# Two-layer graph network with experts: a batch's norm, gates and lists move into the next step's turns

### What is the reference?

```python
def _L1_gnn_ref(x, W, W_root, bias, edge_index, edge_type):
    src, dst = (edge_index[0], edge_index[1])
    seg = dst * r + edge_type
    sums = jax.ops.segment_sum(x[src], seg, num_segments=n * r)
    cnt = jax.ops.segment_sum(jnp.ones_like(src, dtype=x.dtype), seg, num_segments=n * r)
    mean = (sums / jnp.maximum(cnt, 1.0)[:, None]).reshape(n, r, fin)
    out = jnp.einsum('nri,rio->no', mean, W) + x @ W_root + bias
    return jax.nn.relu(out)

def _L1_ffn_ref(x, gate_w, gate_b, W1, b1, W2, b2):
    xf = x.reshape(-1, Dd)
    probs = jax.nn.softmax(xf @ gate_w + gate_b, axis=-1)
    top2_vals, top2_idx = jax.lax.top_k(probs, 2)
    cw = jnp.zeros((N, Ee), dtype=xf.dtype).at[jnp.arange(N)[:, None], top2_idx].add(top2_vals)
    def step(acc, params):
        w1, bb1, w2, bb2, we = params
        h = jax.nn.gelu(xf @ w1 + bb1, approximate=False)
        y = h @ w2 + bb2
        return (acc + we[:, None] * y, None)
    out, _ = jax.lax.scan(step, jnp.zeros_like(xf), (W1, b1, W2, b2, cw.T))
    return out.reshape(Bb, Tt, Dd)

edge_index = jnp.stack([src, dst])
x = x + _L0_gnn_ref(_layernorm(x), src, dst, edge_weight, L0_gnn_weight)
x = x + _L0_ffn_ref(_layernorm(x)[None], ...)[0]
x = x + _L1_gnn_ref(_layernorm(x), L1_gnn_W, L1_gnn_W_root, L1_gnn_bias, edge_index, edge_type_8)
x = x + _L1_ffn_ref(_layernorm(x)[None], L1_ffn_gate_w, ...)[0]
```

### What does the change do?

Nothing of a batch stands at a step's end any more. Its `norm` runs in VectorE at the start of the next step's first turn, and normalised rows (`make_q`), transposition, logits, gates, ranks and lists follow in the slots of that turn; the expert products that stood at a step's end or in the first slots get later slots. The next batch's load of `x2` is issued in slot 4. The last batch keeps its norm and gates behind the last step; its four list products use four buffers of their own instead of one, other PSUM banks, and its transposed gates and biases come after the lists. The routed tiles' gathers run six tiles ahead instead of three, in eight buffers instead of four, and VectorE writes the row indices of a later tile behind the scaling instead of ahead of it. In layer 0 the one-hot of a group is made by four comparisons of 128 columns instead of one of 512.

```diff
+XR = JU
+LEAD = 6
...
-            xs = after[:, 2048:4096].rearrange("p (s t d) -> p s t d", s=4, t=2)
-            xsT = after[:, 4096:5120].rearrange("p (s k c) -> p s k c", s=2, k=KD)
-            yo = after[:, 5120:6144].rearrange("p (s t d) -> p s t d", s=2, t=2)
+            xs = after[:, 2048:6144].rearrange("p (s t d) -> p s t d", s=XR, t=2)
+            xsT = after[:, 6144:7168].rearrange("p (s k c) -> p s k c", s=2, k=KD)
+            yo = after[:, 7168:8192].rearrange("p (s t d) -> p s t d", s=2, t=2)
+            tail_col = after[:, 0:8 * SLOTS].rearrange("p (n a c) -> p n a c", n=4, a=2)
+            tail_row = after[:, 6144:6144 + 4 * P].rearrange("p (n c) -> p n c", n=4)
...
                 if layer == 0:
-                    return nc.vector.tensor_tensor(
-                        S[:, slot, :, :], iota[:, :].unsqueeze(1).to_broadcast([P, 4, P]),
-                        rel_node[:, :].unsqueeze(2).to_broadcast([P, 4, P]), ALU.is_equal)
+                    for j in range(4):
+                        last = nc.vector.tensor_scalar(S[:, slot, j, :], iota[:, :], rel_node[:, j:j + 1], None,
+                                                       ALU.is_equal)
+                    return last
...
-                        if not last or u + 3 < JU:
+                        if not last or u + LEAD < JU:
                             if t == 0:
 
-                                pool.wait_ge(s["tile_idx_in"], m * JU + (u + 4)).then_inc(s["pool_passed"], 1)
-                            gather_rows(u + 3, t)
-
-            for u in range(3):
+                                pool.wait_ge(s["tile_idx_in"], m * JU + (u + LEAD + 1)).then_inc(s["pool_passed"], 1)
+                            gather_rows(u + LEAD, t)
+
+            for u in range(LEAD):
...
             def odd(i, b):
                 turns_of_step(act, b, lambda t, units: act_turn(act, 1, t, units),
-                              {0: [h(0), h(1)], 5: [h(2)]}, {1: [h(3)]})
-                hidden(i, 4)
-                spread(b)
-                transposed(b, 1)
-                store_q(b)
-                exps(b)
+                              {0: [lambda: spread(i * 2)], 1: [lambda: transposed(i * 2, 0), lambda: store_q(i * 2)],
+                               3: [lambda: exps(i * 2), h(0)], 5: [h(1)], 7: [h(2)]}, {2: [h(3)], 5: [h(4)]})
             def even(i, b):
                 turns_of_step(act, b, lambda t, units: act_turn(act, 1, t, units),
-                              {0: [h(5)], 4: [lambda: store_routed(i, i * 2 + 1)], 6: [h(6)]}, {3: [h(7)]})
-                spread(b)
-                transposed(b, 0)
-                store_q(b)
-                exps(b)
+                              {0: [lambda: spread(i * 2 + 1)],
+                               1: [lambda: transposed(i * 2 + 1, 1), lambda: store_q(i * 2 + 1), h(5)],
+                               3: [lambda: exps(i * 2 + 1)], 6: [lambda: store_routed(i, i * 2 + 1)]}, {1: [h(6)], 4: [h(7)]})
                 store_dense(i)
...
             def first():
                 turns_of_step(pe, 0, lambda i, units: pe_turn(pe, 1, i))
-                transpose_q(0)
-                logit_products(0, 0)
             def odd(i, b):
                 turns_of_step(pe, b, lambda t, units: pe_turn(pe, 1, t, units),
-                              {-1: [h(0)], 0: [h(1)], 1: [y(0)], 2: [lambda: transpose_gates(i * 2, 0)],
-                               3: [lambda: gated_biases(i * 2)], 5: [h(2)], 7: [y(1)]},
-                              {1: [h(3)], 4: [y(2)]})
-                hidden(i, 4)
-                transpose_q(b)
-                logit_products(b, 1)
-                output(i, 3)
+                              {1: [lambda: transpose_q(i * 2)], 2: [lambda: logit_products(i * 2, 0)], 3: [h(0)],
+                               4: [lambda: transpose_gates(i * 2, 0)], 5: [lambda: gated_biases(i * 2), h(1)],
+                               6: [y(0)], 7: [h(2)]},
+                              {0: [y(1)], 2: [h(3)], 3: [y(2)], 5: [h(4)], 7: [y(3)]})
             def even(i, b):
                 def l(c):
-                    return lambda: fill_lists(i, c)
+                    return lambda: fill_lists(i, c, bank[7], row_hot[:, :], col_val[:, :, :])
                 turns_of_step(pe, b, lambda t, units: pe_turn(pe, 1, t, units),
-                              {0: [h(5)], 1: [y(4)], 2: [lambda: transpose_gates(i * 2 + 1, 1)],
-                               3: [lambda: gated_biases(i * 2 + 1)], 5: [lambda: ranks(i)], 6: [l(0), h(6)], 7: [l(1)]},
-                              {-1: [l(2)], 1: [l(3), y(5)], 3: [h(7)]})
-                output(i, 6)
-                transpose_q(b)
-                logit_products(b, 0)
-                output(i, 7)
+                              {1: [lambda: transpose_q(i * 2 + 1), h(5)], 2: [lambda: logit_products(i * 2 + 1, 1)],
+                               3: [y(4)], 4: [lambda: transpose_gates(i * 2 + 1, 1)],
+                               5: [lambda: gated_biases(i * 2 + 1)], 6: [lambda: routed_ranks(i)], 7: [l(0)]},
+                              {-1: [l(1)], 0: [l(2)], 1: [l(3), h(6)], 2: [y(5)], 4: [h(7)], 5: [y(6)], 7: [y(7)]})
             steps(pe, first, odd, even, lambda: pe.wait_ge(s["experts_in"], 16 * 2 * NE))
+            transpose_q(NB - 1)
+            logit_products(NB - 1, 1)
+            ranks(NS - 1, bank[5])
+            for c in range(4):
+                fill_lists(NS - 1, c, bank[4], tail_row[:, c, :], tail_col[:, c, :, :])
+                if c == 0:
+                    pe.matmul(bank[6][:, 0:NE], ones[:, :], picked[:, 0, :], start=True, stop=True
+                              ).then_inc(s["total_ps"], 1)
             transpose_gates(NB - 1, 1)
             gated_biases(NB - 1)
...
                 v.tensor_scalar(sd[:, :], mv3[:, :, 1], EPS, None, ALU.add).then_inc(s["x3_var"], 1)
+
+            def make_q(b):
                 dve.wait_ge(s["x3_sd"], b + 1)
                 v.reciprocal(rs3[:, :], sd[:, :])
                 dve.drain()
...
-            def mark(n, c):
+            def mark(c, rows, cols):
                 k, t = divmod(c, 2)
-                if c >= 1:
-
-                    dve.wait_ge(s["lists_ps"], n * 4 + c)
-                v.tensor_scalar(row_hot[:, :], iota[:, :], row_f[:, k, t:t + 1], None, ALU.is_equal)
-                v.tensor_scalar(col_val[:, 0, :], slot_col[:, :], col_f[:, k, t:t + 1], token[:, t:t + 1],
+                v.tensor_scalar(rows, iota[:, :], row_f[:, k, t:t + 1], None, ALU.is_equal)
+                v.tensor_scalar(cols[:, 0, :], slot_col[:, :], col_f[:, k, t:t + 1], token[:, t:t + 1],
                                 ALU.is_equal, ALU.mult)
-                v.tensor_scalar(col_val[:, 1, :], slot_col[:, :], col_f[:, k, t:t + 1], top_p[:, k, t:t + 1],
+                v.tensor_scalar(cols[:, 1, :], slot_col[:, :], col_f[:, k, t:t + 1], top_p[:, k, t:t + 1],
                                 ALU.is_equal, ALU.mult)
                 dve.drain().then_inc(s["hot_ready"], 1)
-            def grow_lists(n):
+            def mark_next(n, c):
+                if c >= 1:
+
+                    dve.wait_ge(s["lists_ps"], n * 4 + c)
+                mark(c, row_hot[:, :], col_val[:, :, :])
+
+            def grow_lists(n, ps):
                 dve.wait_ge(s["lists_ps"], n * 4 + 4)
                 v.tensor_tensor(lists[:, :, 0:SLOTS], lists[:, :, 0:SLOTS],
-                                bank[7][:, 0:2 * SLOTS].rearrange("p (a c) -> p a c", a=2), ALU.add)
+                                ps[:, 0:2 * SLOTS].rearrange("p (a c) -> p a c", a=2), ALU.add)
                 dve.drain()
             def first():
                 turns_of_step(dve, 0, lambda i, units: dve_turn(dve, 1, i))
-                norm(0)
-                read_logits(0)
             def odd(i, b):
                 turns_of_step(dve, b, lambda t, units: dve_turn(dve, 1, t, units),
-                              {0: [lambda: make_gates(i * 2, 0)], 2: [lambda: gates_copied(i * 2)],
-                               3: [lambda: start_output(i * 2), y(0)], 7: [y(1)]}, {4: [y(2)]})
-                norm(b)
-                read_logits(b)
-                add_expert(i, 3)
+                              {-1: [lambda: norm(i * 2)], 0: [lambda: make_q(i * 2)], 2: [lambda: read_logits(i * 2)],
+                               3: [lambda: make_gates(i * 2, 0)], 4: [lambda: gates_copied(i * 2)],
+                               5: [lambda: start_output(i * 2)], 7: [y(0)]},
+                              {1: [y(1)], 4: [y(2)], 7: [y(3)]})
+
+            def finished():
+                dve.drain().then_inc(s["o_ready"], 1)
             def even(i, b):
                 def l(c):
-                    return lambda: mark(i, c)
+                    return lambda: mark_next(i, c)
                 turns_of_step(dve, b, lambda t, units: dve_turn(dve, 1, t, units),
-                              {0: [lambda: make_gates(i * 2 + 1, 1), lambda: make_picks(False)],
```

(163 more changed lines are left out.)

### What does the profiler show before the change?

How to read it: one execution, slowest core, us unless ns; L and a number is a source line. 1 busy time by engine, 2 the same in 40 slices (tenths; PEclk the granted TensorE clock), 3 DMA queues, 4 the chain that set the end, 5 groups by cost and what they waited for, 6 DMA issues and landing times.

```text
span 5961.0 us, 75190 instructions
## 1 busy us (share of the span) xinstructions
PE 4307.5 (72%) x16792; PEld 3174.1 (53%) x16793; DVE 2394.8 (40%) x7284; ACT 1577.6 (26%) x3744; POOL 3253.4 (55%) x3340
## 2 busy tenths in 40 slices
PE   2555566566565579999877778778778777777686
PEld 2444444444444456666555656656566565565565
DVE  5333333333333332222255545545544454544211
ACT  2444444444444322222211111111111111111121
POOL 5777777777777700000275656665656554654244
PEclk9878877787878789999888889989888898998788
DMA  5333333333333312112443333333333332332122
GB/s 176 102 102 102 103 103 101 102 102 101 101 102 102 97 66 79 69 74 79 145 119 95 100 94 99 102 100 95 99 87 99 103 92 81 108 94 74 33 46 43
DMA packets 260908, 562.06 MB, mean 94 GB/s; under 512 B 64929, under 2 KB 119595, under 8 KB 260468
## 3 DMA queue, kind: packets, MB, share of 16 engines
q0 software_dynamic: 162816, 428.03, 25.9%
q1 hardware_dynamic: 77652, 107.15, 5.2%
q10 hardware_dynamic: 20000, 21.50, 1.1%
HBM read 469.39 MB, written 87.03 MB: 93 GB/s over the span
## 4 chain that ended last, share of the span: by engine, by line
PE 45%; POOL 19%; issue 13%; DVE 9%; DVEq 7%; DMA 4%; ACT 2%; POOLq 0%; ACTq 0%; SPq 0%
POOL G L265 19%; PE bank L375 13%; PE bank L927 6%; PE bank L938 6%; PE bank L896 6%; DVE S L310 3%; PE bank L880 3%; PE bank L869 3%; PE bank L1050 2%; DMA G<-table,idx_slot 1%; PE bank L369 1%; DMA out_dram<-G 1%; DVEq L299 1%; PE bank L1063 1%; DVEq L249 1%
## 5 line engine op out<-in xcount | busy, mean ns | idle before, releaser
L265 POOL DMA_INDIRECT G<-table,idx_slot x3136 | 3039.5, 969 | 1543.2 <-issue 941.6
L375 PE MATMUL bank<-G,S 128*128 128x264 f32 (+1 forms) x7040 | 2081.9, 450 | 1031.8 <-DVE S L304 437.1
L375 PEld LDWEIGHTS bank<-G,S 128*128 128x128 f32 x7040 | 1494.9, 222 | 1505.9 <-issue 1063.9
L329 DVE TENSOR_TENSOR acc<-acc,bank 128x264 f32 (+1 forms) x880 | 374.2, 425 | 1184.5 <-PE bank L375 1090.9
L285 ACT ACTIVATE G<-G,w_e 128x256 f32<-128x256 f32 x1568 | 666.7, 496 | 0.0
L310 DVE SCALAR_TENSOR_TENSOR S<-iota,rel_node,bank 128x128 f32<-128x128 f32 x1760 | 493.8, 343 | 233.5 <-PE bank L369 183.2
L708 ACT ACTIVATE qh<-bank,b1e 128x256 f32<-128x256 f32 x384 | 160.9, 470 | 1475.2 <-PE bank L927 1475.2
L483 POOL TENSOR_TENSOR ln_rs<-ln_ve,minus_half 128x2 f32<-128x2 f32 x50 | 34.8, 697 | 804.9 <-DVE ln_ve L1301 804.9
L927 PE MATMUL bank<-qT,wx 128*128 128x256 f32 x1536 | 408.4, 426 | 83.2 <-issue 83.2
L938 PE MATMUL bank<-wx,qh 128*128 128x256 f32 x1536 | 408.3, 426 | 25.5 <-issue 25.5
L927 PEld LDWEIGHTS bank<-qT,wx 128*128 128x128 f32 x1536 | 331.1, 218 | 153.8 <-issue 98.6
(11 more groups left out here) (240 smaller groups left out, 3323.3 us busy)
## 6 DMA issues: line engine op xcount, KB each, us to landing
table<-Y SPq DMA_DIRECT2D x200, 256.0 KB, 2.1
G<-table,idx_slot POOLq DMA_INDIRECT x3136, 2.7
typ_rows<-in_typ_flat SPq DMA_DIRECT2D x392, 48.0 KB
wx<-in_W ACTq DMA_DIRECT2D x16, 512.0 KB, 13.5
wx<-in_x SPq DMA_DIRECT2D x5, 1280.0 KB, 13.6
table<-acc SPq DMA_DIRECT2D x5, 1280.0 KB, 5.9
x_dram<-wx SPq DMA_DIRECT2D x25, 256.0 KB, 2.2
q<-x_dram SPq DMA_DIRECT2D x25, 256.0 KB
```

What stands on the lines that cost most here:

```text
L265: pool.indirect_dma_start(G[:, k, j, 0:D], None, table[:, :], bass.IndirectOffsetOnAxis(ap=idx_slot[:, k, j:j + 1], axis=0),).then_inc(gat ...
L329: return nc.vector.tensor_tensor(rows, rows, ps[:, 0:width], ALU.add)
L375: last = pe.matmul(ps[:, 0:width], S[:, slot, j, :], G[:, k, j, 0:width], start=(j == 0), stop=(j == 3))
```

### What were the times without the change?

| | before |
|---|---|
| median of 3 runs, us | 5958.8 (5952.54 to 5970.42) |
| profiled execution, us | 5962.76 |
| its span, us | 5961.0 |
| busy share PE, PEld, DVE, ACT, POOL | 72%, 53%, 40%, 26%, 55% |
| granted TensorE clock, mean share of full speed | 0.867 |
| largest shares of the chain that ended last | PE 45%, POOL 19%, issue 13%, DVE 9%, DVEq 7%, DMA 4% |

### Faster or slower?

The kernel needs nearly the same time, 0.33% more.

The kernel after takes 5982.37 us (median of 9 runs, 5975.66 to 5994.97) against 5960.89 us (9 runs, 5951.4 to 5982.91): the ratio is 1.0033 with a 95% interval of 1.0019 to 1.0047. It is slower by about a third of a per cent. The profiled execution has a span of 5978.5 us, 17.5 us longer than that of before, and the small difference is the sum of three large ones. The borders are starts of first instructions in the timelines: layer 1 from the first inverse-count product, the tiles from the first gather out of `q_dram`.

The account below looks back on a forecast made before the run. It took GpSimd's gathers to bound layer 0, waiting stores the routed tiles, and step ends without TensorE work to cost layer 1 time. Terms 0, -48, -60 and about -7 sum to -115 us: about 5845 us, range 5730 to 5930.

Parts of the forecast that it names:

- The steps would gain 2.5 us each, 60 us in all: Layer 1's 25 steps: moving work off each step's end takes an estimated 2.5 us off each, 24 x 2.5 = 60 us.
- term for the slots: Layer 1's slots: moved expert products cost about 3.5 us each at the better clock, and slack hides only part.
- The strongest way to be slower: Layer 1's steps: gap stays without TensorE work, slots lengthen in full, some 6 us more a step; 6045 us; slower 0.14.
- The routed tiles would gain 48 us: Routed tiles at the end: gathers six ahead remove a wait, sixteen pairs of tiles at 3.0 us each, -48 us.
- Layer 0 would not move: Layer 0's one-hot: GpSimd's gathers set the pace, 5.1 us per group of four, so four small comparisons gain 0 us.
- The last batch would gain 7 us: End of layer 1: the last batch's four list buffers and deferred sums spare about 7 us once.

### Why was the prediction wrong?

The prediction was 5845 us and faster; the kernel took 5982.37 us against 5960.89 and became slower by 0.33%. The main cause is that the rearranged steps of layer 1 cost 121.8 us. The work that TensorE did at the end of a step, while VectorE passed branches and register reads, moved into the slots (the places ahead of the groups of 512 edges), where it lengthened the step by more than the step's end gave back, and nothing took its place at the end. TensorE's idle time in layer 1's steps rose from 582.4 to 714.6 us while its busy time fell by 10.4. With the old steps and the two other parts of the change the kernel took 5852.42 us (ratio 0.9817 to the kernel before). With two expert products put back at the end of every odd step of the changed kernel it took 5919.11 us: by the ratios to the kernel before, 1.0033 and 0.9921, about 67 us less than with the change. The rest of the loss was not undone by a run of its own.

- *The steps would gain 2.5 us each, 60 us in all.* This is the step that failed, in its term for the slots (the time that the moved work costs there). The forecast let the step's end shrink from 28.3 us to about 15 in which TensorE has nothing, and kept 2.5 us of the 13.3, so that the slots would pay some 10.8. The end was forecast well: it shrank by 12.9 us on the mean step, and TensorE is idle for 14.9 us in it. The slots grew by 17.3 us, 17.2 of them busy time of TensorE: 13.0 expert products, some 2 transposes and logits, which the forecast left out of the slots, and 2.5 the groups' own products, of which the first behind the gap takes 3.4 to 3.8 us, at a granted clock of 0.50 in the one looked at, instead of 1.99 (the three overlap a little). The slack that was to hide part of the products was there, 12.4 us of idle TensorE a step, and they filled some of it: in groups of edges with nothing but expert products ahead of them the idle time fell by 3.2 us, though partly because such groups are fewer. But in groups that also carry transposes, logits, gates or lists TensorE idles 3.4 us longer, most of it where VectorE now makes the gates, so the idle time of the slots stayed at 12.5. 17.3 - 12.9 = 4.4 us a step; the 5.1 of 121.8 / 24 has in it the last stretch of slots and what follows it, which are 35.6 us longer. That VectorE's moved work causes these 3.4 us is read from the waits and was not tested by itself.
- *The strongest way to be slower.* It was named: the gap stays without TensorE work, the moved products and the waits for logits lengthen the slots in full, some 6 us a step. In the main that is what happened, at 4.4 to 5.1 us a step. The trace of the kernel before spoke for it: of the 28.3 us of the step's end that the forecast went by, TensorE was busy for 22.0. Shortening such an end gains time only as far as the work finds idle time elsewhere.
- *The routed tiles would gain 48 us.* Right, with its mechanism: 53.4 us, since nearly every accumulating store now follows the store before it, 4.7 us apart, and two tiles take 18.9 us instead of 21.8.
- *Layer 0 would not move.* Wrong by 51 us. That GpSimd sets the pace there was right, but the mean gather of 0.97 us was taken for its own cost. It held waits: 145 of layer 0's 1568 gathers took over 1.05 us, and 96% of those overlapped the comparison of 512 columns. In four pieces of 128 columns it leaves 8 such gathers. With the wide comparison put back into the changed kernel it took 6028.81 us, by the ratios 44 us more. This miss went the other way and by luck hid a part of the first one.
- *The last batch would gain 7 us.* It gained 0.9 us from its norm to the first tile gather.

The norm's place in front of the first one-hot was not changed by itself. By the trace it is some 2.5 us of the 14.0 us gap, the branches and register reads ahead of it 7.35.

### What carries over to other kernels?

Before moving work out of a gap between two stretches, ask who is idle in the gap: here the bottleneck engine was busy for 20.6 of its 30.8 us, beside another engine's branches, and work that covers a wait costs little where it stands. Moved into a stretch where the same engine is busy for 62.1 of 74.5 us, most of it costs its time, and the wait that it covered comes to light. The work of other engines that moves along can use up the slack that is left. A mean duration in a bound engine's group can hide waits; compare its shortest and its longest instructions before calling the mean a cost.

### What did the runs show of the hardware?

- A gather on GpSimd that starts 0.1 to 0.3 us after VectorE's comparison of 128x512 with two tensor inputs in SBUF takes 1.32 us on the mean (133 gathers in the kernel before); one that meets no such comparison takes 0.95, and so does one that starts 0.1 us or more ahead of it. The Trainium skill, "SBUF — State Buffer", section "Who interferes with whom", says that a VectorE instruction with two SBUF inputs contends with a GpSimd instruction that reads SBUF; the trace agrees, with these numbers. The same section names the scalar form among those that may contend as well; here gathers that overlapped its four pieces of 128 columns took 0.952 us on the mean, against 0.947 for the rest.
- At a step's end VectorE stands for several microseconds behind its branches past code that is not run and at the loop's end. The chain of waits of the kernel after, at an odd step's end and an even one's:

```profile
3527.30 0.06 DVEq L434
3527.37 3.50 issue
...
3634.03 3.75 issue
3637.78 0.04 DVEq L446
3637.82 0.04 issue
3637.85 0.07 DVEq L446
3637.92 3.44 issue
```

  The Trainium skill, "Advanced Engine Details and Errata", section "Control Flow Timing", gives about 108 ns for a compare-and-branch. Here the branch's own record lasts 0.06 to 0.08 us and the gap behind it 3.4 to 3.8, some thirty times the page's figure, and the measurement decides. The trace does show what moves in these gaps. From 3527.37 to 3530.86 us the transfers of the kind "instruction" are, among others, this one:

```profile
q14 instruction: 1, 0.01, 0.6%
```

  In layer 1's steps of the kernel after there are 24 gaps of over 2.5 us behind a branch of VectorE, and each holds a whole packet of queue q14 (8 KB); over the five kernels it is 104 of 104, where a stretch of the mean length of these gaps, set down at random, holds one in about a fifth to a quarter of the tries. That VectorE waits for this code is the nearest reading, but no run moved or removed the load.
